# An attention and FFN block: the last head group's scores and values in runs of two steps

### What does this kernel compute?

```python
x = x + rotated_and_gated(x)                      # one 256x256 product per token here
n = tc_rmsnorm(x, t, g1w, g1b, b1w, b1b)          # t is the condition
q, k, v = n @ Wq.T, n @ Wk.T, n @ Wv.T            # 16 heads of 16
p = softmax(einsum('blhd,bmhd->bhlm', q, k) / 4)
x = x + einsum('bhlm,bmhd->blhd', p, v).reshape(B, L, D) @ Wo.T
m = tc_rmsnorm(x, t, g2w, g2b, b2w, b2b)
x = x + (silu(m @ gate_w.T) * (m @ hid_w.T)) @ out_w.T     # hidden 1024
```

### What does the change do?

On TensorE, the scores of steps 26 and 27 stand in one run, then the values of 25 and 26, the scores of 28 and 29, the values of 27 and 28, the sums of tile 0, the scores of 30 and 31, the projection of tile 0, the values of 29 and 30; the values of 31 stand ahead of the first FFN piece. On ScalarE, the copy of tile 1's outputs stands ahead of the first gate.

```diff
--- before.py
+++ after.py
@@ -694,8 +694,8 @@
                         keep_recips(item[1])
 
             load_silu()
+            copy_last(1)
             gate(0)
-            copy_last(1)
             high_hidden(0)
             for n in range(1, 4):
                 gate(n)
@@ -1207,7 +1207,7 @@
             pe.wait_ge(spread_loaded, 16)
             for item in firsts:
                 fill_ring(item)
-            for s in range(CLOSING + 1):
+            for s in range(FULL + 2):
                 if s == FULL:
                     pe.wait_ge(probs_ready, 2 * (FULL - 1))
                     busy_rows(2 * s, 0, BUSY_LAST_START)
@@ -1234,7 +1234,7 @@
                     if s - 1 not in TURNS:
                         values(s - 1)
                 elif s > FULL:
-                    last_values(s - 1)
+                    last_values(FULL)
 
             def feed(n):
 
@@ -1265,22 +1265,30 @@
                 last.then_inc(h_used, 1)
 
 
+            scores(FULL + 2)
+            scores(FULL + 3)
+            for item in step_items[FULL + 2]:
+                fill_ring(item)
+            last_values(FULL + 1)
+            last_values(FULL + 2)
+            scores(CLOSING)
             scores(CLOSING + 1)
+            last_values(FULL + 3)
+            last_values(CLOSING)
             last_sums(0)
             scores(CLOSING + 2)
+            scores(CLOSING + 3)
             for g in range(LAST):
                 project(g, 0)
             project_last(0)
-            last_values(CLOSING)
-            scores(CLOSING + 3)
             last_values(CLOSING + 1)
+            last_values(CLOSING + 2)
             project(0, 1)
             project(1, 1)
             turn_own(0)
-            last_values(CLOSING + 2)
             project(2, 1)
+            last_values(CLOSING + 3)
             feed(0)
-            last_values(CLOSING + 3)
             feed(1)
             last_sums(1)
             feed(2)
```

### What does the profiler show before the change?

How to read it: one execution, slowest core, us unless ns; L and a number is a source line. 1 busy time by engine, 2 the same in 40 slices (tenths; PEclk the granted TensorE clock), 3 DMA queues, 4 the chain that set the end, 5 groups by cost and what they waited for, 6 DMA issues and landing times.

```text
span 119.8 us, 2683 instructions; the slowest of 8 cores (118.4 to 119.8 us)
## 1 busy us (share of the span) xinstructions
PE 111.6 (93%) x987; PEld 80.7 (67%) x987; DVE 75.5 (63%) x168; ACT 69.6 (58%) x162; POOL 44.9 (37%) x55
## 2 busy tenths in 40 slices
PE   4987898899999999999999999999999999999991
PEld 4966786574656874546544555438777889999990
DVE  0551969696939879997988698920022347664541
ACT  2107088652364266888767776888696745544430
POOL 7306625267044390010021999789350300400000
PEclk9999999999999999999999999999999999999999
DMA  0927381744266564563998000000000000000101
GB/s 12 240 88 291 71 315 31 261 107 95 44 105 104 100 109 82 99 105 81 353 295 366 14 0 0 0 0 8 0 8 0 0 0 5 0 0 0 49 3 44
DMA packets 4677, 10.45 MB, mean 87 GB/s; under 512 B 1160, under 2 KB 2912, under 8 KB 4536
## 3 DMA queue, kind: packets, MB, share of 16 engines
q1 hardware_dynamic: 4088, 9.32, 29.9%
q10 hardware_dynamic: 576, 0.95, 2.5%
HBM read 6.74 MB, written 1.05 MB: 65 GB/s over the span
## 4 chain that ended last, share of the span: by engine, by line
PE 64%; DVE 18%; DMA 9%; ACT 3%; issue 2%; POOL 1%; SPq 1%; ACTq 0%; DVEq 0%; POOLq 0%
PE psum L959 15%; PE psum L1249 12%; DVE half_max L828 11%; DMA x_t<-in_xt 9%; PE psum L1116 8%; PE psum L1131 7%; PE psum L1074 6%; PE psum L1149 4%; PE psum L996 3%; PE psum L1081 2%; DVE xn_hi L788 2%; PE psum L1089 1%; PE psum L1004 1%; ACT xf L575 1%; DVE q_st L835 1%
## 5 line engine op out<-in xcount | busy, mean ns | idle before, releaser
L828 DVE TENSOR_REDUCE half_max<-psum 128x1 f32<-128x512 f32 x64 | 40.5, 685 | 5.8 <-PE psum L1074 5.3
L682 ACT ACTIVATE prob<-psum 128x512 f32<-128x512 f32 x64 | 34.2, 598 | 9.1 <-PE psum L1116 8.4
L1116 PEld LDWEIGHTS psum<-q_st,k_st 50*128 50x128 f32 x160 | 11.3, 185 | 9.8 <-ACT prob L682 7.4
L1249 PE MATMUL psum<-yn,f_rows 128*128 128x128 f32 x128 | 17.0, 276 | 0.0
L1116 PE MATMUL psum<-q_st,k_st 50*128 50x256 f32 (+1 forms) x160 | 16.5, 307 | 0.0
L1074 PE MATMUL psum<-k_st,q_st 50*128 50x512 f32 x64 | 16.1, 447 | 0.4 <-ACT k_st L600 0.2
L1249 PEld LDWEIGHTS psum<-yn,f_rows 128*128 128x128 f32 x128 | 15.6, 191 | 0.2 <-issue 0.2
L1131 PE MATMUL psum<-prob,v_sb 128*32 128x256 f32 x192 | 15.3, 391 | 0.2 <-ACT prob L682 0.2
L434 POOL TENSOR_TENSOR inv_rms<-ms_eps,neg_half 128x2 f32<-128x2 f32 (+1 forms) x6 | 4.3, 723 | 16.7 <-ACT ms_eps L552 16.7
L1074 PEld LDWEIGHTS psum<-k_st,q_st 50*128 50x128 f32 x64 | 7.3, 184 | 4.5 <-issue 3.1
L996 PE MATMUL psum<-rot,x_t 128*128 128x256 f32 x32 | 7.6, 385 | 1.6 <-DMA x_t<-in_xt 1.1
(11 more groups left out here) (133 smaller groups left out, 208.2 us busy)
## 6 DMA issues: line engine op xcount, KB each, us to landing
f_rows<-in_ft SPq DMA_DIRECT2D x1, 3072.0 KB, 13.7
k_st<-k_hi SPq DMA_DIRECT2D x24, 64.0 KB, 2.3
w_raw<-in_wt SPq DMA_DIRECT2D x3, 256.0 KB, 7.3
k_st<-k_lo SPq DMA_DIRECT2D x12, 64.0 KB, 2.4
q_st<-scr_q SPq DMA_DIRECT2D x2, 288.0 KB, 4.6
x_t<-in_xt ACTq DMA_DIRECT2D x1, 512.0 KB, 5.3
x_t<-in_xt SPq DMA_DIRECT2D x1, 512.0 KB, 10.2
wo_raw<-in_wot SPq DMA_DIRECT2D x1, 512.0 KB, 4.4
```

The costliest lines, as they stand in the source:

```text
L682: nc.scalar.activation(prob[:, unit % PROBS, :], score_bank(unit), ACT.Exp, scale=DH ** -0.5).then_inc(probs_ready, 1)
L828: nc.vector.tensor_reduce(out=half_max[:, g % 2, u // 2, u % 2, half:half + 1], in_=ring_bank(item), axis=AX.X, op=ALU.max).then_inc(ring_ ...
L1116: last = nc.tensor.matmul(score_bank(unit)[:, n * width:(n + 1) * width], k_st[half_rows(e), p, kt * P:(kt + 1) * P], q_st[half_rows(e), p ...
L1249: last = nc.tensor.matmul(ffn_bank(n)[:, w, :], gate_hid[:, w, kt, tile(ht)], yn[:, t, kt, :], start=kt == 0, stop=kt == KT - 1)
```

### What were the times without the change?

| what | value |
|---|---|
| time, median of 3 runs | 121.11 us (120.97 to 122.15) |
| the profiled execution's own time | 121.71 us |
| its span, slowest core (0) | 119.8 us |
| spans of the 8 cores | 118.4 to 119.8 us |
| TensorE (PE) busy | 111.6 us, 93% |
| ScalarE (ACT) busy | 69.6 us, 58% |
| VectorE (DVE) busy | 75.5 us, 63% |
| GpSimd (POOL) busy | 44.9 us, 37% |
| granted TensorE clock, core 0 | 1.000 |

### What was predicted before the run?

The prediction took TensorE to set the end where the change acts: 1.2 us less work against waits of 0.9 + 0.3 + 0.5, about 0.5 us slower. It forecast 121.6 us, range 120.6 to 122.4.

### Faster or slower?

The edit cost 2.9% of the run time.

The changed kernel took 125.03 us (median of 4 runs, 124.65 to 125.49) against 121.29 us for the kernel before on the same chip (median of 4): 1.029 times the time, 95% interval 1.019 to 1.039. It is slower by some 3.7 us, outside the predicted range.

The account below looks back on a forecast made before the run.

Parts of the forecast that it names:

- the new order makes TensorE wait for the copy and the exp: Ahead of the values of step 28 (CLOSING): TensorE waits about 0.9 us while ScalarE stands in copy_last(0), one exp behind it.
- the turn waits some 0.5 us for the second norm: After the projection of tile 0: ys ready at about 95.2, the turn waiting some 0.5 us, less work being left between.
- Two short waits ahead, 0.3 us: On TensorE, ahead of the other predicted waits: two short waits, adding 0.3 us together.
- Saved changes of form: On TensorE, among scores, values and projection: some nine changes go at about 0.14 us each, about 1.2 us less work.
- a wait costs its own length: In the sum for TensorE: waits of 0.9, 0.3 and 0.5 us were each counted at just that length.
- The rival it did name: ScalarE keeps up: only the turn's 0.5 us wait stays against 1.2 to 1.5 saved, about 120.3 us; no separate chance given.

### Why was the prediction wrong?

The main cause: with the values of step 28 (the first of the last head group's second tile) right behind those of step 27, TensorE stands still for 0.94 us, while ScalarE holds the second exp of step 28 back behind the copy of tile 0's outputs. Behind that wait TensorE's granted clock fell from 1.00 to 0.50 (1.2 GHz) on 6 of 8 cores in the profiled execution, for 3 to 7 us, and the kernel's time is that of its slowest core. From the scores of steps 24 and 25 to the sums of tile 1, the stretch that the change rearranges, a core took 16.55 us before, 17.53 changed at full clock and 19.92 with the fallen clock: 1.0 us of the slowdown is waiting and order, 2.4 us is the clock. With seven otherwise useless matmuls in the wait, the clock stayed at 1.00 on all cores and the kernel took 1.010 times the time of before instead of 1.029. With the copy behind both exps, which removes the wait, it took 1.005 times, and the clock stayed up as well. Over all executions, each of the eight of kernels with the idle wait had 1 to 6 cores at a mean clock of 0.986 or less; none of the 19 of kernels without it, run beside them, had a core below 0.996.

- **That the new order makes TensorE wait for the copy and the exp: right.** The prediction had about 0.9 us, the trace shows 0.94 on every core. The reason it gave, ScalarE standing in copy_last(0) with an exp behind it, is the one that moving the copy confirmed.
- **That the turn waits some 0.5 us for the second norm: right, at full clock.** It waited 0.51 us on the core that kept its clock. Norm and turn follow the projection by 2.4 us in both kernels, and the change takes work out of that gap.
- **Two short waits ahead, 0.3 us: close.** The second run of two steps of scores took 1.26 us instead of 1.04, a wait of 0.22.
- **Saved changes of form: right in size, wrong in number.** The prediction took 0.14 us each and nine of them, 1.2 us. Two steps of scores in a run save 1.18 - 1.04 = 0.14, two of values 1.14 - 1.01 = 0.13, and only five pairs gained: scores of 26 and 27, of 28 and 29, of 30 and 31, values of 25 and 26, of 29 and 30. The pair of values of 27 and 28 was split by the wait itself. At full clock the stretch grew by 0.98 us, and 0.94 + 0.51 + 0.22 = 1.67 of waits less 0.98 leaves 0.69 saved. That is five times 0.14. Counting this rightly would have made the forecast 1.0 us slower and not 0.5, or 122.1 us, still within the predicted range of 120.6 to 122.4.
- **That a wait costs its own length: wrong, and this is the step that failed.** The prediction has no term for TensorE's clock, which was 1.00 before the change. It added about 0.9 us of idle time to a TensorE that had not stood still so long in this part, and priced it at 0.9. That price holds at full clock. On the cores where the clock fell the same work took 19.92 - 17.53 = 2.4 us more. The rival it did name, that ScalarE keeps up and the time falls to 120.3, lies on the other side; a lower clock was not thought of.
- **A rival raised only after the result, that the long runs of scores themselves lower the clock: not so.** The kernel before with nothing changed but the values of step 28 put right behind those of step 27 has no new run, the same wait of 0.94 us, and took 1.032 times the time, with 3 of 8 cores at a mean clock of 0.972. All long runs with the wait filled kept full clock.

The Trainium skill, page "TensorE: Matmul & The Clock Gate", section "HAM oscillation — how this bites in real kernels", tells of TensorE falling back to half its clock when waits stand between bursts of matmuls. The traces agree on the fall, 0.50 behind the wait of 0.94 us. The waits that the section tells of are much longer than this one, and here the measurement decides. The Trainium skill, page "TensorEngine Tiling (Array Packing)", section "Key Properties", says that a change of tiling mode drains TensorE. The trace fits that, with a cost at the change between scores (50 of 128 rows) and values (32 of 128 columns): 0.13 to 0.14 us less for each pair run together. That the drain is what costs it was not tested.

What stays open: why the same 0.94 us lowered the clock on some cores and not on others. In the profiled execution of the changed kernel it did on 6 of 8, with the values of step 28 moved alone on 3 of 8. Nor is the length of the wait all that counts: waits of 1.08 and 2.12 us in the preparation, 7 to 12 us into the span, left the granted clock at 1.00. How short the wait would have to be to leave the clock alone everywhere was not tried. That the values of step 31 now stand ahead of the first FFN piece was not tested by itself either. What it does alone is unknown; with the wait removed the whole new order, this part included, changed the stretch by 0.04 us.

### What carries over to other kernels?

When a reordering makes a busy TensorE stand still for about a microsecond, price two things: the wait, and the work behind it at half clock, here 2.4 us for a wait of 0.94. The second is a risk and not a certainty: some cores kept their clock, and so did TensorE behind longer waits early in the kernel. A program on eight cores ends with its slowest, so one core whose clock falls is enough. Before TensorE's order is changed to save changes of form, look at what the other engine does while it waits: here an exp stood behind a copy that waited for TensorE, and swapping the two on ScalarE took the loss away, while the savings of the order (0.14 us a pair) only made up for the other waits that it brought, so that the kernel was no faster than before (1.005 times the time).

### What did the runs show of the hardware?

A wait of 0.94 us, between stretches in which TensorE was busy throughout, was followed by a fall of the granted clock to 0.50, with the fall 0.6 us (core 5) to 2.2 us (core 1) behind the wait's end in the changed kernel, and the clock stayed there for 3 to 7 us. The same wait left it at 1.00 on other cores of the same execution. Waits of 1.08 and 2.12 us in the preparation, on cores of other executions, left it at 1.00 too. So did waits of 0.51 to 0.52 us at the turn, on all 16 cores profiled with the wait filled or removed. Seven matmuls whose results nobody reads, put into the wait, kept the clock up on all 8 cores.
